# Second layer of a two-layer graph network: POOL runs eight tiles of gathers before its first output store, and the score loads stand ahead of the x2 fetches

**Profiler page.** One profiled execution on the slowest core, in us unless ns is written; L12 is line 12 of the kernel. 1 busy time (PEld: TensorE's weight loads), 2 busy tenths in 40 slices (PEclk: granted clock), 3 DMA queues, 4 the chain that ended last, 5 costly groups with the idle time before them and its releaser, 6 DMA issues. The chain is left out here.

```text
span 900.3 us, 8413 instructions
## 1 busy us (share of the span) xinstructions
PE 602.6 (67%) x2112; PEld 330.6 (37%) x2112; DVE 595.3 (66%) x1615; ACT 287.7 (32%) x622; POOL 566.1 (63%) x556
## 2 busy tenths in 40 slices
PE   3987774768641355799488898962375686629783
PEld 3554442434321353555155555421122232214231
DVE  4589999799996665899489999760370533522421
ACT  4576555446620011334134454440110111110110
POOL 7888760042077777777777775145457777777772
PEclk9999996889985587999699999995786988968887
DMA  9999999979987948787888886036444667755662
GB/s 306 293 349 345 347 346 390 385 245 363 358 311 215 190 134 293 210 233 230 248 245 269 252 243 206 36 118 223 139 118 118 198 210 242 233 173 178 181 183 89
DMA packets 103959, 212.64 MB, mean 236 GB/s; under 512 B 26098, under 2 KB 27887, under 8 KB 103906
## 3 DMA queue, kind: packets, MB, share of 16 engines
q0 software_dynamic: 37760, 106.96, 41.0%
q1 hardware_dynamic: 59474, 96.39, 32.1%
q10 hardware_dynamic: 6672, 8.69, 2.8%
HBM read 187.25 MB, written 31.58 MB: 243 GB/s over the span
## 5 line engine op out<-in xcount | busy, mean ns | idle before, releaser
L1061 POOL DMA_INDIRECT arena<-table,idx_all x188 | 187.9, 1000 | 58.3 <-issue 55.8
L1452 PE MATMUL bank<-arena 128*128 128x512 f32 x312 | 163.1, 685 | 90.4 <-DMA arena<-table,idx_all 69.9
L1107 POOL DMA_INDIRECT arena<-table,idx_all x156 | 157.0, 1006 | 47.6 <-issue 46.1
L1534 DVE FIND_INDEX8 arena<-ones,arena 128x8 uint32<-128x520 f32 x256 | 177.5, 694 | 0.0
L1335 PE MATMUL bank<-arena 128*128 128x512 f32 x256 | 131.2, 660 | 37.3 <-ACT arena L1144 37.3
L1452 PEld LDWEIGHTS bank<-arena 128*128 128x128 f32 x312 | 66.8, 220 | 186.7 <-issue 152.9
L1376 PE MATMUL bank<-ident,arena 128*128 128x128 f32 x752 | 94.1, 285 | 52.1 <-DVE arena L1656 52.1
L1017 POOL DMA_INDIRECT pair_adj<-in_adj_dram,pair_idx x80 | 102.0, 1275 | 25.7 <-issue 24.5
L1376 PEld LDWEIGHTS bank<-ident,arena 128*128 128x128 f32 x752 | 88.1, 148 | 72.4 <-DVE arena L1656 67.1
L1841 DVE TENSOR_TENSOR bank<-bank,x_all 128x512 f32<-128x512 f32 x32 | 22.3, 696 | 129.9 <-PE bank L1452 129.8
L1656 DVE TENSOR_TENSOR arena<-arena,bank 128x2048 f32<-128x2048 f32 (+8 forms) x32 | 105.2, 3287 | 1.1
(11 more groups left out here) (223 smaller groups left out, 799.1 us busy)
## 6 DMA issues: line engine op xcount, KB each, us to landing
arena<-in_adj_dram SPq DMA_DIRECT2D x31, 2048.0 KB, 16.1
table<-arena ACTq DMA_DIRECT2D x32, 265.0 KB
x_all<-in_x_dram SPq DMA_DIRECT2D x32, 256.0 KB, 12.6
arena<-table,idx_all POOLq DMA_INDIRECT x344, 3.9
table<-arena SPq DMA_DIRECT2D x16, 256.0 KB, 4.1
x_dram<-x_all SPq DMA_DIRECT2D x12, 256.0 KB, 4.1
x_all<-x_dram SPq DMA_DIRECT2D x12, 256.0 KB, 3.7
arena<-in_adj_dram SPq DMA_DIRECT2D x2, 1024.0 KB, 7.0
```

The source lines that it names most:

```text
L1061: g.indirect_dma_start(ring[:, at + k, :], None, table0, bass.IndirectOffsetOnAxis(ap=idx_all[:, s, column:column + 1], axis=0), bounds_ch ...
L1107: g.indirect_dma_start(ring[:, RING1[j] + k, 0:D], None, table1, bass.IndirectOffsetOnAxis(ap=idx_all[:, t, k:k + 1], axis=0), bounds_chec ...
L1452: last = mm(bank[j % 4][:], edge_diag[j % 2][:, k, :], ring[:, RING1[j] + k, 0:D], start=(k == 0), stop=(k == caps(t) - 1))
L1534: found_at = v.max_index(found[u][:, g, :], ones8[:], adj_sb[b][:, g, :])
```

**Timings so far.**

- median of 3 runs: 904.6 us (899.86 to 905.01)
- the profiled execution: 902.04 us, its span 900.3 us
- mean granted TensorE clock: 0.864
- busy: PE, DVE, POOL, ACT: 602.6, 595.3, 566.1, 287.7 us
- L1107, the gathers of layer 1: 156 instructions, 157.0 us busy, 47.6 us idle before them
- L1113, the output stores: 32 instructions, 32.8 us busy, 32.1 us idle before them

**Reference program.**

```python
def _L1_gnn_ref(inst_feature, aggregator_matrix, rel_pair_index, Wq, bq, Wk, bk):
    q = (inst_feature[sub] @ Wq.T + bq).reshape(-1, HEADS, DK)
    k = (inst_feature[obj] @ Wk.T + bk).reshape(-1, HEADS, DK)
    att = ((q * k).sum(-1) / np.sqrt(DK)).T
    scores = zeros.at[:, sub, obj].set(att)          # 10000 pairs
    scores = jnp.where(mask[None], -jnp.inf, scores) # mask: no edge in adj
    scores = scores.at[:, di, di].set(1e-07)
    attn = jax.nn.softmax(scores, axis=2)
    return (attn.sum(axis=0) / HEADS) @ inst_feature
...
h = jnp.maximum(_layernorm(x), 0.0)
x = x + _L0_gnn_ref(h, adj, ...)                     # 8-head graph attention and an MLP
h = jnp.maximum(_layernorm(x), 0.0)
x = x + _L1_gnn_ref(h, adj, ...)
```

**Patch.** POOL gathers tiles 0 to 7 of layer 1 before it stores any output; after each tile from the seventh index on it stores up to two outputs, as long as these are at least three tiles behind. On SP the fetches of x2 for a tile are placed one load of scores later.

```diff
@@ block.sync
             for n in range(QUADS):
                 load_scores(n)
-                while fetched < AWAY and SEQ.index(fetched + XS) < n * QUAD + 1:
+                while fetched < AWAY and SEQ.index(fetched + XS) < n * QUAD - 3:
                     fetch_x2(fetched)
                     fetched += 1
@@ block.gpsimd
+            put_out = 0
             for s in range(TILES):
                 gather_late(s)
...
-                if s >= 3:
-                    scatter_out(s - 3)
-            for s in range(TILES - 3, TILES):
+                if s >= 7:
+                    for _ in range(2):
+                        if put_out <= s - 3:
+                            scatter_out(put_out)
+                            put_out += 1
+            for s in range(put_out, TILES):
                 scatter_out(s)
```

**Effect.** Run time went down by 0.62%.

| | before | changed |
|---|---|---|
| median of 20 runs | 903.39 us (899.86 to 906.75) | 896.37 us (893.88 to 901.85) |
| ratio | 1 | 0.9938, 95% interval 0.9925 to 0.9951 |
| profiled execution, span | 902.04 us, 900.3 us | 894.33 us, 892.5 us |
| busy: PE, DVE, POOL | 602.6, 595.3, 566.1 us | 591.1, 594.2, 565.6 us |
| store of the pair scores -> last output store | 639.05 -> 891.64: 252.59 us | 638.36 -> 883.88: 245.52 us |

The ratio is estimated from the single runs; it is not the quotient of the two medians, which would be 0.9922. So the gain is 5.6 us by the ratio and 7.0 us by the medians.

A forecast was written before the change was run, and what follows sets the result against it. The prediction took POOL's queue to bound the second layer: of 15.7 us of removed waits 9.3 return as new ones, leaving 6.4, so 904.6 - 6.4 = 898.2 us. It predicted 898 us, range 892.5 to 903.5.

The forecast's parts named there:

- POOL bounds the layer: Second layer: POOL's queue sets the time, a gather costing 1.00 us plus 0.30 us of issue.
- both early waits, 15.7 us, go: POOL's waits of 13.80 us before the first output store and 1.86 us before the second vanish, 15.7 us at most.
- DVE's order gives back about half: Tile 5's diagonal, queued on DVE behind tile 3's output, returns 9.3 of the 15.7 us as new POOL waits.
- the earlier score loads change nothing: SP's earlier score loads only remove DVE waits of some 4 us, off a path that is not POOL's.
- 6.4 us were forecast for the store of tile 7: POOL issues tile 7's store at about 713.9 us instead of 720.36, 6.4 us earlier.
- the landing of tile 0's store: Tile 0's store, issued after 26 more gathers at 679.5 us, lands about 1.0 + 3.1 us later, at 683.6.
- 687.2 had been said: TensorE starts tile 5 near 687.2 us instead of 685.92, 1.3 us later, once its diagonal is built.
- the two new waits: POOL, having issued gathers up to tile 10, waits some 5 us for tile 5 and 4 us for tile 7.
- everything gained by tile 7 stays to the end: After tile 7's store both programs have the same POOL order, so the 6.4 us stay to the end.
- The forecast way to be slower: Tile 0's late store delays tile 5 further, stores contend, TensorE and DVE set the rest: about 907 us; over 1% slower 0.04.
- Two small readings of the forecast: The sum 645.6 + 26 x 1.30 = 679.5 us, and tile 5's data being there for 15 us before TensorE starts.
- The predicted 898 us: Whole kernel: 898 us, range 892.5 to 903.5; within 1% 0.69, faster by over 1% 0.27.

**Why the prediction was right, and which of its terms was off.**

The main cause of the measured outcome: the second layer is bound by POOL's queue. The change takes 15.06 us of waiting out of it, and 7.91 us come back as two new waits of POOL, before the stores of tiles 5 and 7, because tile 5's diagonal sits in DVE's queue behind an output that waits for the store of tile 0, which the change has put behind 26 more gathers. The median went from 903.39 to 896.37 us, ratio 0.9938 (0.9925 to 0.9951). In the trace, the time from the small store of the pair scores (just ahead of tile 3's gathers) to the last output store went from 252.59 to 245.52 us, 7.07 us less. From here on this time is called the layer.

- That POOL bounds the layer: right. Its waits over the issue time fell by 7.15 us and the layer got 7.07 us shorter. In the changed kernel, from 640 to 875 us, POOL's 174 instructions were busy for 174.3 us; with 0.30 us of issue for each and the 7.9 us of waiting that makes 234.4 of the 235 us. POOL's 63% of the whole span does not show this.
- That both early waits, 15.7 us, go: right. 0.30 us of each is issue time and stays, so 15.06 us were removed.
- That DVE's order gives back about half: right, and shown from two sides. With only the diagonal of tile 5 built one step earlier, the new waits were gone and the kernel took 888.69 us, ratio 0.9850 (0.9814 to 0.9887). With DVE's order left alone and the first stores after six tiles instead of eight, the waits fell from 7.91 to 2.02 us and the kernel took 891.08 us, ratio 0.9866 (0.9826 to 0.9906).
- That the earlier score loads change nothing: right as far as measured. With only SP's fetches of x2 moved, the ratio was 0.9990 (0.9971 to 1.0008); with only POOL's order changed it was 0.9917 (0.9893 to 0.9941), an interval that overlaps that of the whole change. The 14 us that DVE no longer waits for scores are worth 0.12 us of the layer in the traces.
- The size: 6.4 us were forecast for the store of tile 7, and it came 7.65 us earlier in the layer (73.66 instead of 81.31 us after the store of the pair scores). The term that was mis-sized is the landing of tile 0's store. The prediction put it at 1.0 us for the instruction plus 3.1 us for the landing. But the landing time in the profile already counts from the start of the instruction: the store began at 678.77 us and DVE went on at 681.61, 2.84 us later and not 4.1. With the first stores after six tiles it was 2.84 us again (668.78 to 671.62). So tile 5 started at 685.16 us, where 687.2 had been said; 0.7 us of these 2.0 are the layer's earlier start in this execution, the rest is this term. It is also the difference between 6.4 and 7.65 us. The Trainium skill, "DMA: Bandwidth & Descriptors", section "Anatomy of one DMA — SWDGE (gpsimd) path", fits 2.0 us plus the bytes over 436 GB/s; as an estimate from that page a store of 256 KB would take 2.6 us, near the 2.84 us of this trace.
- Of the two new waits the first was forecast as some 5 us and measured 4.95, the second as 4 us and measured 2.96.
- That everything gained by tile 7 stays to the end: missed by a little. Of 7.65 us, 7.07 arrived. Up to the last output store but one nothing was lost: it began at 883.05 us before and at 874.60 us now, 7.76 us earlier in the layer. Then POOL's wait for the last tile's sums grew from 7.62 to 8.30 us; the tile's ten matmuls took 7.06 instead of 6.23 us.
- The forecast way to be slower, that the late store would set the pace of the rest, did not happen: after the store of tile 7 POOL waits for no output until its last store.
- Two small readings of the forecast were off and do not touch its result: 645.6 + 26 x 1.30 is 679.4 and not 679.5, and tile 5's data lay ready for some 18 us, not 15 (its last gather was issued at 664.44 us, and gathers landed there within 2.4 us).

The predicted 898 us lies 1.6 us above the median. 1.2 us of that is the starting point, 904.6 us from three runs where twenty give 903.39. That the gain itself came so near is in part luck: the landing made the forecast gain 1.3 us too small, and the slower last tile took 0.6 us of that back.

**What to carry to other kernels.**

When stores are moved back so that gathers can run ahead, follow each buffer that the stores free: who waits for it, and what stands behind that wait in the same in-order queue. Here an independent diagonal stood there, and building it one step earlier took another 7.05 us out of the layer, as much as the change itself (7.07 us); the ratio went from 0.9938 to 0.9850. How far to run ahead was set here by the first consumer that needs a store, not by how much room the ring has: first stores after six tiles beat first stores after eight (0.9866 against 0.9938, and 4.07 us of the layer in the traces).

**What the runs showed of the hardware that was not expected.**

The end of the kernel got a little slower each time the middle got faster: POOL's wait before its last store was 7.62 us before, 8.30 us in the changed kernel, and 8.69 and 8.71 us with the diagonal first and with the first stores after six tiles. The last tile's ten matmuls, in TensorE's timeline, before, changed, and with the diagonal first:

```profile
883.14 6.23 PE L1452 MATMUL bank<-arena 128*128 128x512 f32 x10 [4.69 <-DMA arena<-table,idx_all]
```

```profile
874.55 7.06 PE L1458 MATMUL bank<-arena 128*128 128x512 f32 x10 [5.00 <-DMA arena<-table,idx_all]
```

```profile
865.33 7.47 PE L1458 MATMUL bank<-arena 128*128 128x512 f32 x10 [4.95 <-DMA arena<-table,idx_all]
```

The granted clock in the 11 us around them was 0.84, 0.69 and 0.69 of the full 2.4 GHz, after idle times of 4.7 to 5.0 us in all three. A mean between 0.5 and 1 says that the engine ran at 1.2 GHz for a part of the stretch. Why the slow part came to be longer was not tried; there is one profile of each kernel.
